# Other slots for TensorE's MLP and attention work in a pipelined transformer block

### Which function is being tuned?

```python
strain = disp_win - disp[:, :, :, None, :]          # 64 lags, 16 heads, 16 features
bond_act = gelu(strain @ W_strain + rel_emb @ W_pos)
damage_act = gelu(strain @ W_dmg + b_dmg)
logits = bond_act @ W_bond - 10 * sigmoid(damage_act @ W_dmg_out + b_dmg_out)
out = einsum('bntd,bntde->bnte', softmax(logits), val_win) @ W_cproj
x = layernorm(x + out)
h = silu(x @ w1.T * w1_s) * (x @ w2.T * w2_s)
h = gelu(h @ h1.T * h1_s); h = gelu(h @ h2.T * h2_s)
x = layernorm(x + h @ w3.T * w3_s)
```

### What does the change do?

Only the tables change: which slot each item stands in, on each engine. Halves of h1 and h2 that stood in slots 26, 30, 2 and 6 move, h1_0, h1_2, h2_0, h2_2 and mlpout are done in one slot (23, 27, 31, 3, 7), the maximum and exp stand two or three slots later, blocks and the second value rows later too.

```diff
-    "up2": V2 + 19, "gate3": V2 + 21, "up3": V2 + 21, "h1_0": V2 + 23, "h1_1": V2 + 25, "h1_2": V2 + 28,
-    "h1_3": V2 + 30, "h2_0": V3 + 1, "h2_1": V3 + 3, "h2_2": V3 + 5, "h2_3": V3 + 7, "mlpout": V3 + 9,
+    "up2": V2 + 19, "gate3": V2 + 21, "up3": V2 + 21, "h1_0": V2 + 23, "h1_1": V2 + 24, "h1_2": V2 + 27,
+    "h1_3": V2 + 28, "h2_0": V2 + 31, "h2_1": V3 + 0, "h2_2": V3 + 3, "h2_3": V3 + 4, "mlpout": V3 + 7,
 }
 PE_MLP_SECOND = {
-    "h1_0": V2 + 24, "h1_1": V2 + 26, "h1_2": V2 + 29, "h1_3": V2 + 31, "h2_0": V3 + 2, "h2_1": V3 + 4,
-    "h2_2": V3 + 6, "h2_3": V3 + 7, "mlpout": V3 + 10,
+    "h1_0": V2 + 23, "h1_1": V2 + 25, "h1_2": V2 + 27, "h1_3": V2 + 29, "h2_0": V2 + 31, "h2_1": V3 + 1,
+    "h2_2": V3 + 3, "h2_3": V3 + 5, "mlpout": V3 + 7,
 }
 PE_ATT = {
-    "cproj": V2 + 6, "maxT": V1 + 5, "maxTT": V1 + 7, "maxB": V1 + 9, "val0": V1 + 13, "ev0a": V1 + 15,
-    "ev0b": V1 + 16, "ev1a": V1 + 17, "ev1b": V1 + 18, "ev2a": V1 + 19, "ev2b": V1 + 20, "ev3a": V1 + 21,
-    "ev3b": V1 + 23, "val1": V1 + 28, "heads0": V1 + 25, "heads1": V1 + 30,
+    "maxT": V1 + 8, "cproj": V2 + 8, "maxTT": V1 + 10, "maxB": V1 + 12, "val0": V1 + 14, "ev0a": V1 + 16,
+    "ev0b": V1 + 16, "ev1a": V1 + 18, "ev1b": V1 + 19, "ev2a": V1 + 20, "ev2b": V1 + 20, "ev3a": V1 + 23,
+    "ev3b": V1 + 24, "val1": V2 + 0, "heads0": V1 + 27, "heads1": V2 + 2,
 }
-PE_BLOCK = [V1 + 25, V1 + 26, V1 + 27, V1 + 28, V1 + 30, V1 + 31, V2 + 1, V2 + 2]
-PE_PROJ = [-STEP + 22, -STEP + 25, -STEP + 30, -STEP + 30]
+PE_BLOCK = [V1 + 27, V1 + 28, V1 + 29, V1 + 31, V2 + 2, V2 + 3, V2 + 4, V2 + 5]
+PE_PROJ = [-STEP + 22, -STEP + 26, -STEP + 30, -STEP + 30]
 ACT_AT = {
-    "tanh": [4 * g + 3 for g in range(NG)], "proj": [-STEP + 23, -STEP + 26], "copy_max": V1 + 8,
-    "exp": V1 + 12, "values": [V1 + 14, V1 + 29], "yT": V2 + 14, "gate": [V2 + 15, V2 + 17, V2 + 19, V2 + 21],
-    "h1": [V2 + 25, V2 + 27, V2 + 30, V3 + 0], "h2": [V3 + 3, V3 + 5, V3 + 7, V3 + 8],
+    "tanh": [4 * g + 3 for g in range(NG)], "proj": [-STEP + 23, -STEP + 27], "copy_max": V1 + 11,
+    "exp": V1 + 14, "values": [V1 + 15, V2 + 0], "yT": V2 + 13, "gate": [V2 + 15, V2 + 17, V2 + 19, V2 + 21],
+    "h1": [V2 + 24, V2 + 26, V2 + 28, V2 + 30], "h2": [V3 + 0, V3 + 2, V3 + 4, V3 + 6],
 }
 DVE_AT = {
-    "lag_max": V1 + 9, "subtract": [V1 + 13, V1 + 13, V1 + 13, V1 + 13, V1 + 14, V1 + 14, V1 + 14, V1 + 14],
-    "evict_a": [V1 + 19, V1 + 21, V1 + 23, V1 + 25], "evict_b": [V1 + 20, V1 + 22, V1 + 24, V1 + 27],
-    "normalise": [V1 + 31, V2 + 6], "residual": V2 + 10, "norm1": V2 + 13,
-    "gate": [V2 + 18, V2 + 20, V2 + 22, V2 + 24], "mlp_residual": V3 + 14, "norm2": V3 + 17, "copy_a": [0, 0],
-    "copy_d": [-STEP + 27, -STEP + 30],
+    "lag_max": V1 + 12, "subtract": [V1 + 15, V1 + 15, V1 + 15, V1 + 15, V1 + 16, V1 + 16, V1 + 16, V1 + 16],
+    "evict_a": [V1 + 19, V1 + 21, V1 + 23, V1 + 26], "evict_b": [V1 + 19, V1 + 22, V1 + 23, V1 + 27],
+    "normalise": [V2 + 2, V2 + 9], "residual": V2 + 12, "norm1": V2 + 15,
+    "gate": [V2 + 18, V2 + 20, V2 + 22, V2 + 24], "mlp_residual": V3 + 10, "norm2": V3 + 13, "copy_a": [0, 0],
+    "copy_d": [-STEP + 26, -STEP + 30],
 }
-POOL_AT = {"rstd1": V2 + 11, "rstd2": V3 + 14}
+POOL_AT = {"rstd1": V2 + 13, "rstd2": V3 + 11}
```

### Where does the old version spend its time?

The page is one execution under the profiler, slowest core; times in us unless marked ns, Lnnn a source line. Parts: engine busy times, 40 slices in busy tenths (PEclk is TensorE's granted clock), DMA queues, the critical chain, the costliest instruction groups (busy, mean ns, idle before and its releaser), DMA issues. The chain is left out here.

```text
span 2542.1 us, 47106 instructions
## 1 busy us (share of the span) xinstructions
PE 2156.9 (85%) x20428; PEld 833.8 (33%) x20428; DVE 1819.7 (72%) x2285; ACT 2059.5 (81%) x1492; POOL 2046.1 (80%) x600
## 2 busy tenths in 40 slices
PE   5547779899897989989898898989889898998887
PEld 1002323333332333333333333323333332333453
DVE  6696776877867687786768778676876867687332
ACT  6968988898988889898888988898898889889321
POOL 7978998797988879798887978888798888979100
PEclk8978989999999999999899998999999899999999
DMA  4000404122140412204041220404122040412250
GB/s 150 1 7 15 102 8 92 26 63 59 29 87 11 92 26 63 60 23 92 12 88 30 63 59 21 93 12 87 31 62 60 22 93 13 84 30 56 62 109 9
DMA packets 426190, 133.66 MB, mean 53 GB/s; under 512 B 400000, under 2 KB 417536, under 8 KB 425472
## 3 DMA queue, kind: packets, MB, share of 16 engines
q1 hardware_dynamic: 425984, 130.65, 23.4%
HBM read 83.96 MB, written 42.47 MB: 50 GB/s over the span
## 5 line engine op out<-in xcount | busy, mean ns | idle before, releaser
L469 POOL TENSOR_TENSOR zp<-dsub,pair 128x2048 f32<-128x2048 f32 (+1 forms) x384 | 1518.9, 3980 | 125.6 <-PE LD L899 113.5
L547 DVE SCALAR_TENSOR_TENSOR zv<-pair,relR,PA 128x992 f32<-128x992 f32 (+7 forms) x1008 | 1174.7, 1215 | 215.9 <-PE LB L899 213.4
L758 ACT ACTIVATE zp<-zp 128x1856 f32<-128x1856 f32 (+8 forms) x512 | 914.1, 1785 | 28.9 <-DVE w3t L692 15.7
L758 ACT ACTIVATE zv<-zv 128x1856 f32<-128x1856 f32 (+8 forms) x512 | 913.0, 1783 | 1.4 <-DVE zv L547 1.4
L899 PE MATMUL LD<-zp,ctr 128*32 128x496 f32 (+7 forms) x4032 | 543.1, 603 | 219.0 <-ACT zp L758 218.8
L899 PE MATMUL LB<-zv,ctr 128*32 128x496 f32 (+7 forms) x4032 | 546.6, 605 | 58.1 <-ACT zv L758 50.4
L469 POOL TENSOR_TENSOR zp<-pair,dsub 128x2048 f32<-128x2048 f32 x128 | 488.6, 3817 | 68.2 <-PE LD L899 68.2
L999 PE MATMUL W<-hid,h1t 128*128 128x512 f32 x512 | 252.9, 619 | 0.6 <-DVE hid L663 0.6
L763 ACT ACTIVATE th<-LD,bcol 128x512 f32<-128x512 f32 (+7 forms) x128 | 84.5, 660 | 207.0 <-PE LD L899 206.8
L999 PE MATMUL W<-hid,h2t 128*128 128x512 f32 x512 | 248.1, 616 | 0.0
L474 POOL TENSOR_TENSOR ve<-mv,epst 128x4 f32<-128x4 f32 x32 | 6.4, 199 | 293.1 <-DVE mv L635 293.1
(11 more groups left out here) (110 smaller groups left out, 1745.2 us busy)
## 6 DMA issues: line engine op xcount, KB each, us to landing
band<-band_scratch SPq DMA_DIRECT2D x128, 512.0 KB, 4.5
band_scratch<-ev SPq DMA_DIRECT2D x64, 512.0 KB, 3.8
band_scratch<-logit SPq DMA_DIRECT2D x4, 1152.0 KB, 13.0
xTp<-in_xT SPq DMA_DIRECT2D x16, 256.0 KB, 4.5
xTv<-gmax SPq DMA_DIRECT2D x256, 16.0 KB
xTv<-in_xT SPq DMA_DIRECT2D x16, 256.0 KB, 2.7
rows<-in_x SPq DMA_DIRECT2D x16, 256.0 KB, 4.0
out<-rows SPq DMA_DIRECT2D x16, 256.0 KB, 2.3
```

The source lines that it names most:

```text
L469: pool.tensor_tensor(o, first_in, second_in, ALU.subtract).then_inc(zp_ready, 1)
L547: ins = dve.scalar_tensor_tensor(out=z[:, i, :, 0:w], in0=pair_at(par, BOND, lag, [[T, 2], [1, w]]), scalar=relR[:, 63 - lag:64 - lag], in ...
L758: act.activation(z, z, ACT.Gelu, bias=0.0, scale=sign).then_inc(g_ready, 1)
```

### What were the times without the change?

| | |
|---|---|
| time, median of 3 runs (lowest to highest) | 2540.05 us (2539.35 to 2544.01) |
| profiled execution: time, span | 2543.77 us, 2542.1 us |
| TensorE matmul busy | 2156.9 us (85%) |
| ScalarE busy | 2059.5 us (81%) |
| GpSimd busy | 2046.1 us (80%) |
| VectorE busy | 1819.7 us (72%) |
| ScalarE's tanh waiting for LD | 206.8 us |
| GpSimd waiting for the statistics (mv) | 293.1 us |
| one gelu of ScalarE, mean | 1.78 us |
| granted TensorE clock, mean | 0.948 of full speed |

### Faster or slower?

The changed kernel takes 2668.37 us (median of 4 runs, 2667.7 to 2668.74) beside 2540.7 us for the kernel before: a ratio of 1.05, 95% interval 1.0482 to 1.0518, 127.7 us slower. The profiled execution of after took 2668.74 us, its span is 2667.0 us.

What follows compares the result with a forecast made beforehand. The prediction took ScalarE and TensorE in turn as the bound; per batch -6.9 + 5.8 + 5.2 + 2.7 = +6.8 us, over 14 to 15 batches +95, shaded to +75. It forecast 2615 us, range 2530 to 2660.

Steps and rivals of the forecast that it cites:

- A group lasts as long as the longer of ScalarE's and TensorE's work in it: Whole loop: ScalarE's tanh waits for a group's last damage product, so the longer engine's work between two such products sets it.
- For slots 8 to 11: Slots 8 to 11: maxB gone and mlpout done in slot 7, 5.4 us saved per batch.
- For slots 0 to 3: Slot 0: ScalarE waits for val1 behind TensorE's work; group 23.0 instead of 17.8 us, 5.2 lost per batch.
- The direction and the rivals: Whole kernel: chances of slower 0.72, within 0.2% 0.06, faster 0.22.
- The other side: Slots 0 and 13: TensorE catches up ahead, new waits mostly vanish, saved waits give 2475 us; faster had chance 0.22.
- The wait for yT: Slot 13: ScalarE arrives some 8 us after its tanh, yT after 13.9; a new wait of 5.8 us per batch.
- The small terms: Slots 23 to 31 and 4 to 7 save about 1.5 us; transposed weight pairs and moved value copy cost 2.7.
- Shading the sum: Whole kernel: +95 us lowered to +75, since TensorE may be less far behind.
- The sum of rows: Whole kernel: +6.8 us per batch over 14 to 15 batches, +95 us.

### Why was the prediction right in its mechanism and its range too low?

**The cause.** The change made the kernel 127.7 us slower (2540.7 to 2668.4 us) because ScalarE now stands still twice in each batch for data that TensorE makes too late: 7.7 us for the second value rows (val1) in slot 0 and 9.7 us for yT, the transposed y, in slot 13 (means over 16 batches; both together were 13.5 us in the whole run before). That is more than the tanh waits that it saves (206.8 to 53.1 us over the run). Both copies now stand in the slot in which TensorE makes what they copy, one slot behind it before. For the value rows TensorE is behind with MLP work. For yT the change also moved maxB (the matmuls that spread the maximum over the rows) three slots later and the first normalisation two, and let ScalarE copy yT ahead of exp instead of behind it; so a chain through VectorE and TensorE now ends right in front of the copy. With val1 moved three slots earlier and its copy one slot later, the changed kernel took 2604.8 us; with the maximum and the first normalisation one slot earlier, and the copy of yT left in its slot, 2576.4; with both, 2507.4, 1.3% below the kernel before.

**A group lasts as long as the longer of ScalarE's and TensorE's work in it: right.** The prediction took each stretch between two tanhs apart in that way. For slots 8 to 11 it forecast 14.7 us instead of 20.1; 14.56 was measured. For slots 0 to 3 it forecast 23.0 instead of 17.8, from a wait for the value rows behind one and a half pieces of the second hidden layer (h2_0, half of h2_1) and four bond and damage products and blocks; 22.96 was measured, and the wait was 7.72 us in the batch read.

**The direction and the rivals: right.** The prediction gave slower a chance of 0.72. The other side, 2475 us, rested on TensorE having caught up before slots 0 and 13. It hadn't: in slot 0 it starts two MLP halves (3.70 us) at the moment when ScalarE starts its tanh, and then has four products and blocks, one more half and val1 to do, while ScalarE's chunk there is half the size. With the two waits all but taken out the kernel took 2507.4 us, so even then the saved waits were worth 33 us and not the 65 of that forecast.

**The wait for yT: right in kind, mis-sized; this is the step that failed.** The prediction forecast 5.8 us more for slots 12 to 15; the group grew from 22.39 to 31.80 us, 9.4 more. It counted 13.9 us from ScalarE's tanh to yT, which leaves room for the tanh, the copy of the maximum, two gelus, a bond product, maxB, four subtractions, the normalisation and the transposition (13.9 us together by their rows) and for no wait between them: the bond product of slot 12 starts there as soon as its gelu is done. But that product is the first of a group and must wait for VectorE to combine the group before it, and the change had put both layer norms' statistics and the second norm's scaling on VectorE in slots 10 to 13, ahead of that combine. The combine began 5.9 us after the start of the tanh (1132.83 to 1138.71), against 1.5 us in the trace before (1093.53 to 1094.98). In the stretch from 1132 to 1140 us of the trace after VectorE was busy 7.96 of 8.00 us, and TensorE waited 2.60 us for the combine. Two smaller parts came on top, at a lower granted clock: the bond product took 1.59 us and maxB 4.81, beside 1.05 and 3.62 in the rows before. The copy of yT so began 17.3 us after its tanh (1132.83 to 1150.12) instead of the 13.9 forecast. This term alone, 3.6 us a batch, is more than the 2.9 by which the batch period was missed (158.42 less 148.76 is 9.7; the forecast was 6.8). With the maximum and the first normalisation one slot earlier the combine still began 5.3 us after the tanh (1096.51 to 1101.76), but maxB and the normalisation no longer stood behind it, and the group fell to 25.07 us.

**The small terms: near in sum.** The other five groups together changed by +0.6 us a batch (forecast +1.2): two of them lost 3.2 us and three gained 2.6, where the forecast had 2.7 of cost and 1.5 of saving.

**Shading the sum: wrong.** The sum of rows was +95 us; the prediction took 20 off because TensorE might be less far behind, and set the upper end of its range at 2660, 8 us short. It showed no row for that, and the trace after shows TensorE as far behind or farther: from the tanh to the copy of the value rows it was 10.3 us (forecast 10.7), to that of yT 17.3 (forecast 13.9). Without it the forecast would have been 2635 us, still 33 short; the wait for yT is the larger part of the miss. The measured 127.7 us are the 9.7 us of the period over some 13 batches; the prediction took 14 to 15, which hid a little of the miss.

**What the placement behind the last damage product is worth.** With the MLP tables of the change alone the kernel took 2530.8 us, 0.41% faster than before. That removed 150 us of tanh waits (206.8 to 56.3), but ScalarE then came earlier to exp and waited there 69.9 us (11.4 before) for the subtractions: from the start of maxB to exp it was 16.1 us instead of 13.7, in part because the second norm's scaling (1.36 us) now stood between them on VectorE. Smaller waits for blocks, projections and hidden layers took most of the rest. With the attention tables alone it took 2685.1 us.

**Order on ScalarE.** During the 9.28 us of the wait for yT (1140.84 to 1150.12) no gelu starts, although GpSimd had the chunk of slot 14 ready at 1140.5 and VectorE at 1138.8. The Trainium skill, page "TensorE: Matmul & The Clock Gate", section "Architectural detail: the array is 16× 32×32, not 1× 128×128", says that ScalarE's and VectorE's queues are strictly first in, first out. The trace agrees: the gelus of slot 14 start at 1150.62, right behind the copy that began at 1150.12.

### What carries over to other kernels?

In a software pipeline of in-order engines, write down for each moved item the producer's and the consumer's place, and count the time between them on both engines: a consumer in its producer's own slot stalls as soon as the producer's engine is behind or a chain through other engines ends in front of the producer, and everything else on the consumer's engine stalls with it. Either end can be moved: the value rows were made earlier and copied later, while for yT it was enough to move the chain ahead of it. Sum a schedule group by group as the longer of the engines' work, and follow every wait of a product back through its bank as well as its data, since a neighbour's crowded queue (here VectorE's combine) can be the last to release it. A wait that goes may only uncover the next chain, so look at what the saved engine reaches earlier.

### What did the hardware show?

TensorE ran slower after the new waits: the same 20428 instructions were busy for 2229.2 us, 2156.9 before, and 2132.8 with both waits all but taken out. Busy time by engine in stretches of the trace after (columns: us, busy us and instructions of PE, PEld, DVE, ACT, POOL, then granted clock, DMA share, GB/s):

```profile
1132.00:1140.00 8.00, 3.30 (x31) 0.53 (x26) 7.96 (x18) 8.00 (x7) 7.92 (x4) 0.99 0.11 34
1140.00:1146.00 6.00, 6.00 (x48) 1.62 (x40) 2.00 (x3) 0.84 (x1) 6.00 (x3) 0.74 0.01 3
1146.00:1150.00 4.00, 0.99 (x9) 0.42 (x4) 4.00 (x9) 0.00 (x0) 4.00 (x2) 1.00 0.00 0
1150.00:1164.00 14.00, 8.63 (x41) 2.16 (x40) 8.42 (x10) 13.77 (x8) 6.34 (x2) 0.62 0.00 0
...
1042.00:1132.00 90.00, 85.93 (x974) 35.96 (x974) 63.34 (x75) 75.14 (x57) 71.72 (x22) 0.98 0.26 55
```

In the 90 us up to slot 11 the granted clock was 0.98, near the level of 2.4 GHz. From 1132 to 1140 TensorE worked for 3.30 of 8 us, as it waited for a gelu (1.80 us) and for the combine (2.60 us), and in the 6 us behind that the clock was 0.74. From 1146 to 1150 it worked for 0.99 of 4 us, as it waited for the normalised y, and from 1150 to 1164 the clock was 0.62, nearer to the level of 1.2 GHz than to the other. The Trainium skill, page "TensorE: Matmul & The Clock Gate", section "What's actually happening", says that the slow state is the default and that activity releases it. The trace agrees in so far as the clock fell behind these two waits, by these numbers.

The kernel before has such a stretch too, after TensorE had worked for 1.11 of 8 us during exp (1097 to 1105):

```profile
1105.00:1112.00 7.00, 6.24 (x40) 2.51 (x44) 1.99 (x2) 6.81 (x6) 7.00 (x3) 0.69 0.00 0
```

What is new is that the slow clock meets maxB, where it cost about 1.2 us of the chain (4.81 us beside 3.62 before, at a clock of 1.00). So a wait of TensorE costs a little twice: the engine is idle during it, and the work that comes next is slower, some of it in a chain that ScalarE then waits for.
